# Language-model tower on one core: causal zeros set by GpSimd after the exponent, and one broadcast product for the gate weights

## What was changed

Steps b23 to b30 no longer multiply by the mask. After the exponents of a step, GpSimd runs an affine_select on the 128x128 block on the diagonal of each of the four heads (128x512 in all) that writes zero where the key lies behind the query; the product with the values (new steps p0 to p7, on their own in the order) waits for it through the semaphore psel. Where a score tile holds several heads, two heads that share a key go through one product. The gate weights of both sequences are transposed together and broadcast by one product of 128 columns. The ring of gated inputs has 4 buffers instead of 6, hh has 3 instead of 2. The orders of all engines are rewritten, with SKEW the same and p=3 added.

```diff
@@ -17,7 +17,7 @@
 NCH = NE + NE // 2
-RING = 6
+RING = 4
 NEG = -1.0e30
@@ -41,7 +41,7 @@
         identb = sb("identb", [P, P], bf16)
-        maskb = sb("maskb", [P, 2 * P], bf16)
+        maskb = sb("maskb", [P, P], bf16)
         chunkmask = sb("chunkmask", [P, P])
@@ -65,7 +65,7 @@
         w2 = sb("w2", [P, NCH, D])
-        sele = sb("sele", [P, NE * D], bf16)
+        sele = sb("sele", [P, NE * P], bf16)
         idx = sb("idx", [P, NP * G], i32)
@@ -94,7 +94,7 @@
-        pad = sb("pad", [P, 1])
+        pad = sb("pad", [P, 1 + 2 * NT])
         ktok = sb("ktok", [P, NT, P])
@@ -137,7 +137,7 @@
         wp = sb("wp", [P, G, PIECES, NE], bf16)
-        wT = sb("wT", [P, 2, T], bf16)
+        wT = sb("wT", [P, T], bf16)
         sl = sb("sl", [P, 2, 2, T])
@@ -145,12 +145,12 @@
         hsq = atm[:, 0, :].rearrange("p (g d) -> p g d", d=D)
-        hh = sb("hh", [P, 2, 2, T])
+        hh = sb("hh", [P, 3, 2, T])
         ot = sb("ot", [P, G, D])
-        maskf = mn[:, 1, 0:2 * P]
-        self32 = ab[:, 0, 0:NE * D]
+        maskf = mn[:, 1, 0:P]
+        self32 = ab[:, 0:2, :].rearrange("p a t -> p (a t)")
@@ -167,24 +167,25 @@
-        SKEW = dict(f=0, g=1, m=2, q=2, b=3, a=4, e=4, h=4, x=5, c=5, d=5)
-
-
-        ORDER = ("x0 b38 x1 a32 m0 b39 b5 m1 a33 x2 f0 b40 c0 a34 m2 m3 c1 m4 c2 m5 d1 m6 x3 d2 m18 b41 g1 x4 x5 "
-            "g2 m19 d3 c3 g3 g4 a35 g7 c4 x6 c5 b6 b7 m7 b8 b9 m8 d4 b10 m11 b11 m9 d5 a36 b12 m10 c6 b13 a37 "
-            "b42 g8 c7 x7 d6 b14 m12 b15 a38 m13 b16 g9 b17 d7 b18 g5 g18 b19 c8 b20 d8 d9 b21 c9 g17 e0 m14 "
-            "g6 m15 b43 b22 c10 g10 d10 g19 c11 e1 e2 g11 d11 c22 b23 g12 e7 c23 q0 e8 e11 b24 m16 b25 m17 "
-            "b26 g13 b27 g14 g15 q1 q2 q3 g16 e12 b28 q4 e3 b29 b30 h0 b31 e4").split()
-
-        READ_ACT = ("b38 m0 m1 b39 b5 c0 b40 b41 g1 a34 c1 c2 c3 g4 c4 g7 a36 c5 m7 m8 m11 m10 c6 m12 g8 c7 g9 g5 c8 "
-            "g18 c9 m15 b22 e0 c10 g17 g10 g19 e1 e7 c22 b23 b24 q0 b25 g12 b26 b27 g14 b28 b29 e3 b30 b31 h0").split()
-
-        READ_DVE = ("x0 x1 a32 a33 x2 g1 c0 m2 g2 c1 m3 m4 m5 c2 x3 x4 x5 m6 m18 c3 m19 a35 c4 x6 a37 b6 b8 b9 b10 "
-            "b11 c5 m9 b12 m12 c6 m13 b13 x7 b14 b16 b17 m14 b18 c7 b19 c8 b20 b21 m15 b43 c9 m16 c10 c11 g6 "
-            "e2 m17 e8 g11 e11 c23 e12 g13 g15 e4 g16 q1 q2 q3").split()
-
-        READ_POOL = ("b38 b39 b40 b41 g2 g3 m5 f0 b42 a37 m13 m14 a38 m16 m17 g15 g16 q2 q4").split()
+        SKEW = dict(f=0, g=1, m=2, q=2, b=3, p=3, a=4, e=4, h=4, x=5, c=5, d=5)
+
+
+        ORDER = ("b38 g1 a32 m0 x0 x1 b39 a33 m1 x2 b5 c0 m2 g2 c1 m3 x3 f0 a34 c2 m4 b40 d1 d2 m5 g3 c3 m6 x4 a35 "
+            "g4 a36 c4 x5 g7 d3 d4 b41 a37 m18 b6 m19 m7 b7 b8 b9 m8 c5 m11 b10 m9 d5 x6 b11 c6 b12 m10 b13 "
+            "b42 g8 c7 x7 b14 b15 b16 g9 b17 d6 b18 g5 b19 g18 c8 e0 b20 d7 d8 g17 g6 e1 m12 b21 c9 m13 b43 "
+            "e2 g10 b22 g19 c10 e7 m14 d9 c11 d10 e8 d11 e11 b23 c22 b24 q0 b25 p0 a38 b26 p1 q1 m15 q2 p2 "
+            "g11 b27 g12 q3 q4 c23 m16 g13 g14 g15 p3 b28 e12 p4 b29 g16 b30 m17 b31 p5 h0 p6 e3 p7 e4").split()
+
+        READ_ACT = ("m0 m1 b38 c0 b39 b5 b40 g1 c1 b41 a34 c2 c3 a36 g4 g7 c4 m7 m8 c5 m11 c6 m10 m12 g8 c7 g9 g5 e0 "
+            "m15 g18 g17 c8 g10 c9 g19 b22 e1 c10 e7 g12 b23 c22 b24 q0 b25 b26 g14 b27 b28 b29 b30 h0 e3 b31").split()
+
+        READ_DVE = ("a32 x0 x1 x2 a33 g1 c0 m2 m3 c1 x3 g2 c2 m4 m5 c3 a35 x4 c4 x5 m6 m18 m19 b6 b8 b9 a37 c5 b10 m9 "
+            "b11 m12 x6 b12 c6 m13 b13 x7 b14 b16 m14 b17 b18 c7 b19 m15 b20 m16 c8 b21 b43 g6 c9 e2 m17 c10 "
+            "g11 c11 g13 e8 e11 q1 c23 g15 q2 g16 e12 q3 e4").split()
+
+        READ_POOL = ("b38 b39 b40 b41 g2 g3 m5 f0 b42 a37 a38 m13 m14 m16 m17 b23 b24 b25 b26 g15 b27 b28 b29 b30 q2 "
+            "g16 q4").split()
@@ -211,7 +212,7 @@
                 4: [("c0", f"c{NCH - 1}")], 5: [("c0", f"c{NCH - 1}"), ("b23", "b30")],
-                7: [("c0", "c22"), ("b24", "b31")]}
+                7: [("c0", "c22"), ("p0", "p7")]}
@@ -240,7 +241,7 @@
                     USERS[bank].append((step, [("pexp", len(EXPS))]))
-            if step == "b24":
+            if step == "p0":
                 USERS[7].append((step, [("yT", 2)]))
@@ -256,7 +257,7 @@
             smax=len(MAXIMA),
-            mp=5, mrow=1, m_out=16, m_in=16, pexp=len(EXPS), yT=2, rden=2, yn=2, ynT=1, x2=1, hx=1, x2sq=1, b_var=1,
+            mp=5, mrow=1, m_out=16, m_in=16, pexp=len(EXPS), psel=2 * NT, yT=2, rden=2, yn=2, ynT=1, x2=1, hx=1, x2sq=1, b_var=1,
             b_v=1, b_bits=1, b_half=1, b_guess=1, b_newton=12, fl=1,
@@ -446,7 +447,7 @@
                 for b in range(2):
-                    last = mm(obank[D * b:D * b + D, :], w2[:, j, :], hh[:, j % 2, b, :],
+                    last = mm(obank[D * b:D * b + D, :], w2[:, j, :], hh[:, j % 3, b, :],
                               start=j == 0, stop=j == NCH - 1)
@@ -461,7 +462,7 @@
                 b, t = k // NT, k % NT
-                pe.wait_ge(s["pexp"], upto("pexp", n, len([x for x in EXPS if (x[1], x[2]) <= (b, t)])))
+                pe.wait_ge(s["psel"], upto("psel", n, k + 1))
                 if t == 0 and b:
@@ -570,7 +571,7 @@
                             ends = sring[u % 2][:, 0:m * w].rearrange("p (h w) -> p h w", w=w)[:, :, t * P:w]
-                            last = mm(ends, identb[:, :], maskb[:, 0:P].unsqueeze(1).to_broadcast([P, m, P]), start=False,
+                            last = mm(ends, identb[:, :], maskb[:, :].unsqueeze(1).to_broadcast([P, m, P]), start=False,
                                       skip_group_check=True)
@@ -584,25 +585,21 @@
                                 pe.wait_ge(s[name], value)
-                        if k == 24:
-                            for name, value in before(step, 7, it, stages):
-                                pe.wait_ge(s[name], value)
                         for u, (_, b, t, h, m) in [x for x in enumerate(EXPS) if x[1][0] == step]:
                             w = T - t * P
-                            for x in range(m):
-                                mm(ering[u % 3][:, x * w:(x + 1) * w], ks[:, b * NKV + (h + x) // 2, t * P:(t + 1) * P],
-                                   qs[:, b * NH + h + x, t * P:T], start=x == 0, stop=False,
+                            wide = min(m, 2)
+                            for x in range(0, m, wide):
+                                last = mm(ering[u % 3][:, x * w:(x + wide) * w], ks[:, b * NKV + (h + x) // 2, t * P:(t + 1) * P],
+                                   qs[:, b * NH + h + x:b * NH + h + x + wide, t * P:T], start=x == 0, stop=x + wide == m,
                                    skip_group_check=True)
-                            ends = ering[u % 3][:, 0:m * w].rearrange("p (h w) -> p h w", w=w)[:, :, 0:P]
-                            last = mm(ends, identb[:, :], maskb[:, P:2 * P].unsqueeze(1).to_broadcast([P, m, P]),
-                                      start=False, skip_group_check=True)
                             last.then_inc(s["pe_st"], 1)
-                        if k > 23:
-                            pv(n, k - 24)
-                    if step == "b31":
-                        pv(n, 7)
+                    if c == "p":
+                        if k == 0:
+                            for name, value in before(step, 7, it, stages):
+                                pe.wait_ge(s[name], value)
+                        pv(n, k)
                     if step in ("a32", "a33"):
@@ -625,15 +622,12 @@
                         pe.wait_ge(s["wT"], upto("wT", n))
-                        for b in range(2):
-                            last = mm(misc[D * b:D * b + D, :], sele[:, k * D:(k + 1) * D], wT[:, b, :])
-                        done(step, last)
+                        done(step, mm(misc[:, :], sele[:, k * P:(k + 1) * P], wT[:, :]))
                     if step == "e3":
                         pe.wait_ge(s["wp"], full("wp", n))
-                        for g in range(G):
-                            col = (g % 2) * T + (g // 2) * P
-                            last = pe.transpose(misc[:, :].bitcast(bf16)[0:PIECES * NE, col:col + P],
-                                                wp[:, g, :, :].rearrange("p a b -> p (a b)"), identb[:, :])
+                        for t in range(NT):
+                            last = mm(misc[0:2 * PIECES * NE, t * P:(t + 1) * P],
+                                      wp[:, 2 * t:2 * t + 2, :, :].rearrange("p b a e -> p (b a e)"), identb[:, :])
                         done(step, last)
@@ -818,8 +812,7 @@
                         act.wait_ge(s["pe_prep"], upto("pe_prep", n, NTH[step]))
-                        act.activation(wT[0:PIECES * NE, :, :].rearrange("p b t -> p (b t)"),
-                                       misc[:, :].bitcast(bf16)[0:PIECES * NE, :], ACT.Copy).then_inc(s["wT"], 1)
+                        act.activation(wT[0:2 * PIECES * NE, :], misc[0:2 * PIECES * NE, :], ACT.Copy).then_inc(s["wT"], 1)
```

(32 more changed lines are left out.)

## The computation

```python
h = _L0_tok_ref(x, table, 3, 64)
h = h + _L0_attn_ref(_layernorm(h), ...)      # recurrent memory, gates, rms norm
h = h + _L0_ffn_ref(_layernorm(h), ...)
# inside _L0_ffn_ref
scores = jnp.einsum('bhtd,bhsd->bhts', q, k) / jnp.sqrt(jnp.float32(HD))
scores = jnp.where(causal[None, None], scores, jnp.float32(-1e+30))
att = jax.nn.softmax(scores, axis=-1)
y = jnp.einsum('bhts,bhsd->bhtd', att, v)
...
weights = jnp.sum(tp[..., None] * jax.nn.one_hot(ti, NE), axis=1)   # two of eight are not zero
for e in range(NE):
    hh = jax.nn.silu(flat @ w1[e].T) * (flat @ w3[e].T)
    out = out + weights[:, e:e + 1] * (hh @ w2[e].T)
```

## Where the time went without the edit

| what | value |
|---|---|
| time, median of 3 runs | 1527.16 us (1523.28 to 1528.53) |
| profiled execution | 1521.45 us, span 1519.6 us |
| busy, whole span | TensorE 1326.9 us (87%), VectorE 1118.3 (74%), ScalarE 766.6 (50%), GpSimd 669.0 (44%) |
| busy in the stretch from 500 to 580 us | TensorE 76.89, VectorE 66.08, ScalarE 44.09, GpSimd 41.11 of 80 us |
| TensorE's waits from 400 to 1100 us | for the exponents (ScalarE, line 795) 8.3 us, for utok (ScalarE, line 738) 7.2 us, for hh (VectorE, line 1171) 4.2 us |

### One profiled run, no edit

One profiled execution on the slowest core, in us unless ns is written; L12 is line 12 of the kernel. 1 busy time (PEld: TensorE's weight loads), 2 busy tenths in 40 slices (PEclk: granted clock), 3 DMA queues, 4 the chain that ended last, 5 costly groups with the idle time before them and its releaser, 6 DMA issues.

```text
span 1519.6 us, 25935 instructions
## 1 busy us (share of the span) xinstructions
PE 1326.9 (87%) x8210; PEld 599.5 (39%) x8272; DVE 1118.3 (74%) x2348; ACT 766.6 (50%) x1191; POOL 669.0 (44%) x1245
## 2 busy tenths in 40 slices
PE   0464777999999999999999999999999999999978
PEld 0233343434444444434343444444443534433322
DVE  2326668788887878788888878788888888857444
ACT  0323546465564737374655646383746565353432
POOL 4457374627364454535272644446353524320000
PEclk9855889999999999999999999999999999999989
DMA  4002030203020110302020201102020202020000
GB/s 123 7 8 50 6 54 2 55 9 55 3 57 6 33 28 8 54 8 54 8 54 1 57 4 43 17 14 48 8 54 8 48 9 47 3 54 9 1 8 7
DMA packets 39908, 42.58 MB, mean 28 GB/s; under 512 B 23040, under 2 KB 33664, under 8 KB 38272
## 3 DMA queue, kind: packets, MB, share of 16 engines
q1 hardware_dynamic: 35760, 37.71, 10.7%
q0 software_dynamic: 4096, 4.20, 3.4%
HBM read 27.87 MB, written 14.02 MB: 28 GB/s over the span
## 4 chain that ended last, share of the span: by engine, by line
PE 60%; DVE 19%; issue 9%; ACT 7%; POOL 3%; DMA 1%; SPq 1%; ACTq 0%; DVEq 0%; POOLq 0%
PE psum L429 55%; PE psum L435 3%; DVE hh L1171 3%; DVE nm L1046 2%; ACT sl L831 2%; ACT pr L795 1%; DVE mext L922 1%; DVE gcum L930 1%; DVE ls L1113 1%; DVE mn L911 1%; DVE xg L1164 1%; DVE mn L934 1%; PE psum L523 1%; DVE kT L905 1%; ACT wexp L727 1%
## 5 line engine op out<-in xcount | busy, mean ns | idle before, releaser
L831 ACT ACTIVATE sl<-psum 128x1024 f32<-128x1024 f32 x192 | 196.5, 1023 | 270.8 <-PE psum L429 260.2
L1171 DVE TENSOR_TENSOR hh<-psum,sl 128x1024 f32<-128x1024 f32 x192 | 234.9, 1224 | 118.4 <-PE psum L429 56.1
L1046 DVE TENSOR_REDUCE nm<-psum 128x1 f32<-128x384 f32 (+3 forms) x352 | 210.9, 638 | 57.2 <-PE psum L429 56.5
L429 PE MATMUL psum<-xh,w 64*128 64x512 f32 x768 | 217.4, 639 | 19.4 <-ACT utok L738 8.4
L429 PE MATMUL psum<-xg,w 64*64 64x512 f32 (+1 forms) x1024 | 207.9, 616 | 8.1 <-DVE hh L1171 7.6
L429 PE MATMUL psum<-hh,w 128*64 128x512 f32 x768 | 197.5, 607 | 1.1 <-DVE hh L1171 1.1
L795 ACT ACTIVATE pr<-psum 128x512 f32<-128x512 f32 (+1 forms) x352 | 171.9, 564 | 39.0 <-PE psum L429 38.3
L429 PE MATMUL psum<-maskb,identb 128*128 128x128 bf16 (+2 forms) x704 | 172.8, 246 | 15.8 <-issue 7.0
L1212 POOL DMA_INDIRECT x<-in_table,idxc x128 | 122.4, 956 | 40.9 <-issue 38.4
L357 POOL TENSOR_TENSOR mt<-mt 128x8 f32<-128x8 f32 (+1 forms) x96 | 19.9, 207 | 248.6 <-DVE mt L346 243.6
L429 PE MATMUL psum<-ks,qs 128*128 128x128 bf16 (+3 forms) x482 | 108.7, 299 | 15.7 <-DVE nm L1046 11.8
(11 more groups left out here) (224 smaller groups left out, 2318.0 us busy)
## 6 DMA issues: line engine op xcount, KB each, us to landing
qs<-qscr SPq DMA_DIRECT2D x32, 256.0 KB
qscr<-qp SPq DMA_DIRECT2D x16, 384.0 KB, 2.5
qs<-qscr SPq DMA_DIRECT2D x32, 128.0 KB
out<-ot SPq DMA_DIRECT2D x32, 128.0 KB, 2.0
kscr<-kp SPq DMA_DIRECT2D x16, 192.0 KB, 2.7
ks<-kscr SPq DMA_DIRECT2D x16, 192.0 KB
x<-in_table,idxc POOLq DMA_INDIRECT x128
ks<-kscr SPq DMA_DIRECT2D x16, 128.0 KB
```

What stands on the lines that cost most here:

```text
L429: return pe.matmul(out, lhsT, rhs, start=start, stop=stop, **k)
L831: act.activation(sl[:, u % 2, :, :], h1pair, ACT.Silu).then_inc(s["silu"], 1)
L1046: dve.tensor_reduce(out=nm[:, t, b * NH + h:b * NH + h + m], in_=sring[u % 2][:, 0:m * w].rearrange("p (h w) -> p h w", w=w), axis=AX, op= ...
L1171: tt(out=hh[:, k % 2, :, :], in0=h3pair, in1=sl[:, k % 2, :, :], op=ALU.mult).then_inc(s["hh"], 1)
```

## Forecast, written ahead of the run

The prediction took TensorE, busy 76.89 of 80 us in the steady part, to bound the kernel. From 1527 us it took 30 us of TensorE work and added 11 us of waits for selections: 1508 us, range 1482 to 1537.

## On the chip

Run time went up by 1.2%.

The changed kernel took 1544.53 us (1539.6 to 1547.69, four runs), the kernel before 1525.22 us beside it: 1.0124 times as long, 95% interval 1.0082 to 1.0167. The prediction was 1508 us, faster, with a range of 1482 to 1537.

A forecast was written before the change was run, and what follows sets the result against it.

The forecast's parts named there:

- The saving on TensorE: TensorE, steady part: removed mask products save 1.7 us per pair, four gate-weight transposes 0.2; 1.9 in all, 30 us over 16 pairs.
- The selections: GpSimd, between exponents and value products: eight per pair at 1.3 us each, partly hidden; 0.7 us per pair charged, 11 us.
- One broadcast product for both sequences: TensorE, gate weights: one product for both sequences saves almost nothing; a pair costs 0.21 us, its halves already side by side.
- The strongest way to slower: GpSimd's 5 us of products and selections' latency hardly hidden: TensorE stands 3 us more per pair, 48 us, 1545 us; slower 0.25.

The follow-up runs named there:

- e1: Not a run: a step in ScalarE's order, which the changed kernel puts directly ahead of the last Silu step; the text doesn't say what it computes.

## Afterwards

### Why the prediction was wrong

**The main cause is ScalarE's rewritten order.** It puts the gates' exponent and logarithm between the last Silu steps of the experts, so that ScalarE loads function tables 87 times instead of 39, 1.28 us each, four more in every full round. They fall in a stretch in which ScalarE has no wait left, ahead of hh (VectorE's product with the Silu), of the expert products behind it and of the attention's exponents. With the two functions replaced by copies of the same length, no step moved, the changed kernel took 1520.3 us instead of 1544.5 and a pair 82.6 us instead of 84.5. Set against the kernel before beside each run, 1.0124 times became 0.9989: the loads cost some 20 us, the whole loss of 19. With the same alternation put into the kernel before, and no other part of the change, that kernel took 1558.3 us, 36 us more. The prediction read the new orders of TensorE and GpSimd and not ScalarE's. There the diff showed c8 g10 c9 g19 b22 e1 c10 where c10 g17 g10 g19 had stood (the c steps are Silu, g10 and g19 the gates' exponent and logarithm). This is the first step that failed: ScalarE stood at nothing in the sum, and no rival had the loads.

The Trainium skill ("ScalarE: Activation LUTs", "Rules for kernel authors") says to do all functions of one table set before the switch to another, and the trace agrees: 39 loads so ordered, 87 not. The same page of the Trainium skill ("What ACT_TABLE_LOAD costs") gives 1283 ns for the load and about 1380 ns more for a drain; the load is 1283 ns here too, but from the end of one activation to the start of the next a switch took 1.31 us (576.52 to 577.83), so the drain doesn't show.

**The saving on TensorE had nearly the right size and the wrong worth.** The prediction took 1.9 us of work per pair off TensorE and counted all of it, 30 us, because TensorE was busy 77 of 80 us. The work did go: TensorE was busy 79.7 us per pair before and 78.0 after. But with the mask products taken out of the kernel before and nothing put in their place the time fell by 6.4 us only, and the pair went from 83.2 to 83.1 us. This is the second step that failed. TensorE's wait for the attention's exponents rose from 7.4 to 18.4 us in eight pairs, and more than half of that is a wait behind VectorE: from its last hh to the step that ScalarE needs ahead of those exponents VectorE works without a pause, 13.9 us in every pair with or without the mask products (read from the traces; no run shortened that stretch). TensorE's share of 96% and VectorE's of 83% over the round hid that most of these products stood in a stretch with another limit.

**The selections were over-priced.** The prediction took 1.3 us each and charged 0.7 us of new wait per pair, 11 us. One took 0.64 us, with 0.20 for a small product ahead of it. Leaving them out took 7 us off while the loads were there (84.0 us per pair instead of 84.5), and 0.3 us, which is no difference, once the loads were gone.

**One broadcast product for both sequences saves nothing in time: right.** The whole product holds TensorE 0.22 us, a pair of half products 0.21.

**The strongest way to slower named the right time for the wrong reason.** It gave 1545 us by TensorE standing 3 us per pair behind GpSimd's three products and the selections. TensorE does stand 2.8 us more per pair (6.3 idle against 3.5), but of the waits put down to products with the values, those for a selection come to 1.8 us in the whole run, and without the selections the kernel still took 1537.3 us, which rules that mechanism out as the main one.

**What stays open.** The extra loads delay hh and the exponents, and they also push small VectorE operations beside GpSimd's work, where they are stretched (VectorE was busy 72.0 us per pair, 69.7 without the loads); the two ways weren't priced apart, but the second looks the smaller, since without the selections VectorE was back at 69.2 us and the kernel was still at 1537.3. With the loads gone the changed order takes 82.6 us per pair in the middle (82.7 without the selections too), 0.6 less than before, and yet the time is level. Its last three steps from pair to pair are 82.0, 74.5 and 62.5 us, against 80.6, 72.7 and 61.0 before, 4.7 us more together, so the new order gives back at the end most of what it gains; which of its steps does that wasn't tried. Nor was an order that keeps one load for both functions and makes no new wait: three attempts to move them, and one to give the old order the selections alone, each ran into a wait on another engine (1552.6 to 1648.3 us).

### What to carry to other kernels

When a diff rewrites the orders of engines, read that of ScalarE for the sequence of functions and count the table switches, above all where it has no wait; a profile's instruction count that rises with no new work points to them. Before work taken off a busy engine is counted as time, ask in the stretch where it stands which engine feeds the next step, and whether some engine has no idle time there, whatever its share over the round. To price a suspected cost in a tightly ordered kernel, take away the cost and leave every step in place; moved steps bring waits of their own, here larger than the cost.

### What the runs showed of the hardware

GpSimd's selection of 128x512 took 0.64 us, half of its product of two tensors of that size (1.27 us). And small VectorE operations that run beside GpSimd's products of two tensors are stretched several times: 0.22 to 0.23 us before, 0.96 to 0.98 us on average in the changed kernel for the two at lines 1130 and 1131, where they meet GpSimd's products. VectorE's and GpSimd's timelines of the changed kernel:

```profile
597.42 1.13 DVE L1130 TENSOR_TENSOR lg<-lg,ls 128x64 f32<-128x64 f32 x1
598.58 1.19 DVE L1131 TENSOR_TENSOR lg<-lg 128x64 f32<-128x64 f32 x1
```

```profile
597.20 1.27 POOL L1215 TENSOR_TENSOR ek<-eexp,kT 128x512 f32<-128x512 f32 x1
598.42 1.27 POOL L1217 TENSOR_TENSOR wqx<-wexp,qT 128x512 f32<-128x512 f32 x1
```

VectorE's two operations end as GpSimd's do, within 0.1 us. In the changed kernel without the selections the same two meet no work of GpSimd and take 0.23 us each; there the operation at line 1133 meets two of its products and takes 1.23 us in 13 of 16 rounds instead of 0.20. The Trainium skill ("GPSIMD Engine Reference", "Key points") says that the two engines share their SBUF interfaces and contend where VectorE has two inputs there; the traces agree with that.
